# The last eight heads of a convolution as three fp32r products of split operands

**Profile.** How to read it: one execution, slowest core, us unless ns; L and a number is a source line. 1 busy time by engine, 2 the same in 40 slices (tenths; PEclk the granted TensorE clock), 3 DMA queues, 4 the chain that set the end, 5 groups by cost and what they waited for, 6 DMA issues and landing times.

```text
span 128.4 us, 1834 instructions
## 1 busy us (share of the span) xinstructions
PE 119.7 (93%) x686; PEld 100.9 (79%) x686; DVE 67.7 (53%) x170; ACT 39.6 (31%) x65; POOL 15.2 (12%) x52
## 2 busy tenths in 40 slices
PE   4549999999997899999999999999999999999991
PEld 4437578738884788888788888789999999999991
DVE  0046917888998899749299923320422422422431
ACT  0346630771941416990108096033000000000000
POOL 6003300000578810000000000000000000000000
DMA  3989993000000000000006599995169999943224
GB/s 64 158 295 399 425 392 157 0 5 3 0 0 0 0 5 0 3 0 0 0 10 209 156 281 292 289 280 211 39 221 285 364 356 373 356 171 146 82 101 144
DMA packets 10313, 20.13 MB, mean 157 GB/s; under 512 B 1922, under 2 KB 2594, under 8 KB 9890
## 3 DMA queue, kind: packets, MB, share of 16 engines
q1 hardware_dynamic: 9586, 18.91, 44.9%
q10 hardware_dynamic: 720, 1.11, 3.2%
HBM read 15.75 MB, written 5.59 MB: 166 GB/s over the span
## 4 chain that ended last, share of the span: by engine, by line
PE 79%; DVE 11%; ACT 4%; ACTq 4%; issue 1%; DVEq 0%
PE cv L736 29%; PE bank L692 7%; PE bank L694 7%; PE bank L695 7%; PE bank L679 4%; PE bank L682 3%; PE bank L685 3%; PE bank L706 2%; PE bank L708 2%; PE bank L707 2%; PE ps_h L653 2%; PE ps_h L656 2%; PE ps_h L659 2%; ACTq L285 2%; PE ps_r L671 2%; ACTq L286 1%
## 5 line engine op out<-in xcount | busy, mean ns | idle before, releaser
L736 PE MATMUL cv<-x,g 128*128 128x256 f32 (+1 forms) x248 | 37.4, 314 | 0.0
L736 PEld LDWEIGHTS cv<-x,g 128*128 128x128 f32 x248 | 35.9, 191 | 1.7
L528 DVE COPY_PREDICATED x<-mask,cv 128x512 f32<-128x512 int32 (+1 forms) x16 | 11.4, 715 | 28.6 <-PE cv L736 28.6
L692 PE MATMUL bank<-x_hi,w_hi 128*128 128x512 f32 x48 | 19.0, 396 | 0.0
L694 PE MATMUL bank<-x_hi,w_lo 128*128 128x512 f32 x48 | 18.7, 390 | 0.0
L695 PE MATMUL bank<-x_lo,w_hi 128*128 128x512 f32 x48 | 18.7, 390 | 0.0
L422 DVE TENSOR_TENSOR x_lo<-x,x_hi 128x512 fp32r<-128x512 f32 x16 | 10.9, 715 | 9.5 <-ACT x_hi L292 9.5
L337 ACT ACTIVATE x<-bank 128x512 f32<-128x512 f32 x16 | 9.6, 598 | 18.9 <-PE bank L708 17.7
L695 PEld LDWEIGHTS bank<-x_lo,w_hi 128*128 128x128 f32 x48 | 9.0, 188 | 1.9
L692 PEld LDWEIGHTS bank<-x_hi,w_hi 128*128 128x128 f32 x48 | 9.0, 188 | 1.8
L694 PEld LDWEIGHTS bank<-x_hi,w_lo 128*128 128x128 f32 x48 | 9.0, 188 | 1.8
(11 more groups left out here) (170 smaller groups left out, 142.2 us busy)
## 6 DMA issues: line engine op xcount, KB each, us to landing
g<-shifts SPq DMA_DIRECT2D x32, 256.0 KB, 5.4
y<-x SPq DMA_DIRECT2D x15, 256.0 KB, 4.2
x<-xt SPq DMA_DIRECT2D x3, 1024.0 KB, 11.0
shifts<-kpad SPq DMA_DIRECT2D x2, 640.0 KB, 4.1
w_f<-wt ACTq DMA_DIRECT2D x4, 256.0 KB, 9.7
x<-xt SPq DMA_DIRECT2D x4, 256.0 KB, 9.4
a_f<-at SPq DMA_DIRECT2D x1, 256.0 KB, 10.4
b_f<-bt SPq DMA_DIRECT2D x1, 256.0 KB, 7.2
```

Of the source, the lines that this page charges most:

```text
L528: V.copy_predicated(o, m_, ps[:, 0:nh * KB * B].rearrange("p (h f) -> p h f", h=nh))\
L692: T.matmul(bank[o][:], w_hi[:, k, P * o:P * (o + 1)], x_hi[:, t % 2, k], start=(k == 0), stop=False)
L736: last = T.matmul(acc[:, i, d:KB], g[:, q % SLOTS, h % 2, P * d:P * (d + 1)], x1(t)[:, h % ROWS, 0:KB - d], start=(d == 0), stop=(d == KB ...
```

**Starting point.**

| What | Value |
|---|---|
| time, median of 3 runs | 131.76 us (131.55 to 132.05) |
| profiled execution: its time / its span | 130.52 us / 128.4 us |
| granted TensorE clock | 1.00 |
| PE busy | 119.7 us, 93% of the span |
| weight loads (PEld) busy | 100.9 us, 79% |
| DVE busy | 67.7 us, 53% |
| ACT busy | 39.6 us, 31%, none after the 30th of 40 slices |
| share of line 736 (convolution) in the chain that ended last | 29% |
| load of one head's `g` (256 KB), issue to landing | 5.4 us median |

**Computes.**

```python
# x: (B=64, H=32, L=512), fp32
base = einsum('btd,od->bto', x, W)
logits = einsum('btd,ed->bte', x, Wr) + bias      # 8 experts, top 2, softmax -> gates
h = einsum('btd,erd->bter', x, A)
x = x + base + SCALING * einsum('bter,bte,eor->bto', h, gates, Bm)
# second layer: K (H, L) is built from 64 complex decays per head
n = 2 * L
y = irfft(rfft(x, n) * rfft(K, n)[None], n)[..., :L]      # causal convolution along L
y = y + x * D[:, None]
return x + y * (arange(L) < length[:, None])[:, None, :]
```

**Change tried.** The products of the last tile (heads 24 to 31, q = 12 to 15) are computed as three fp32r products each. ACT rounds the four blocks of `x` of the last tile and the four pairs of `g` to high parts; DVE subtracts for the low parts, one block ahead of each unit of the first tile, one pair ahead of each unit of the third. The parts of `g` lie in the tiles `w_hi`, `w_lo`, `x_hi[:, 1]`, `x_lo[:, 1]`, those of `x` in `x_hi[:, 0]`, `x_lo[:, 0]`, which the linear layer has done with by then.

```diff
+        Q_SPLIT = PER_TILE * (TILES - 1)
+
+        def split_parts(q):
+
+            i = q - Q_SPLIT
+            part = slice(2 * (i % 2), 2 * (i % 2) + 2)
+            return (w_hi[:, part], w_lo[:, part]) if i < 2 else (x_hi[:, 1, part], x_lo[:, 1, part])
 ...
             first_layer(3)
+            act.wait_ge(s_x1, KB * TILES)
+            for i in range(KB):
+                S.activation(x_hi[:, 0, i], x[:, TILES - 1, i], ACT.Copy).then_inc(s_gx_hi, 1)
+            for q in range(Q_SPLIT, H // 2):
+                act.wait_ge(s_g[q % SLOTS], 64)
+                S.activation(split_parts(q)[0], g[:, q % SLOTS], ACT.Copy).then_inc(s_gx_hi, 1)
 ...
                 for n in units_of(t):
                     h0, nh, ps = UNITS[n]
+                    if t == 0:
+                        dve.wait_ge(s_gx_hi, n + 1)
+                        V.tensor_tensor(x_lo[:, 0, n], x[:, TILES - 1, n], x_hi[:, 0, n].bitcast(F32), ALU.subtract)\
+                         .then_inc(s_gx_lo, 1)
+                    if t == TILES - 2:
+                        q = n + PER_TILE
+                        dve.wait_ge(s_gx_hi, KB + q - Q_SPLIT + 1)
+                        g_hi, g_lo = split_parts(q)
+                        V.tensor_tensor(g_lo, g[:, q % SLOTS], g_hi.bitcast(F32), ALU.subtract).then_inc(s_gx_lo, 1)
                     dve.wait_ge(s_conv, n + 1)
 ...
                         for d in range(KB):
+                            if t == TILES - 1:
+                                pe.wait_ge(s_gx_lo, KB + q - Q_SPLIT + 1)
+                                g_hi, g_lo = (v[:, h % 2, P * d:P * (d + 1)] for v in split_parts(q))
+                                x1_hi, x1_lo = (v[:, 0].rearrange("p k n -> p (k n)")
+                                                .rearrange("p (h k b) -> p h k b", h=ROWS, k=KB)[:, h % ROWS, 0:KB - d]
+                                                for v in (x_hi, x_lo))
+                                out = acc[:, i, d:KB]
+                                T.matmul(out, g_hi, x1_hi, start=(d == 0), stop=False)
+                                T.matmul(out, g_hi, x1_lo, start=False, stop=False)
+                                last = T.matmul(out, g_lo, x1_hi, start=False, stop=(d == KB - 1))
+                                continue
                             last = T.matmul(acc[:, i, d:KB], g[:, q % SLOTS, h % 2, P * d:P * (d + 1)],
                                             x1(t)[:, h % ROWS, 0:KB - d], start=(d == 0), stop=(d == KB - 1))
```

More of the change, by code:

```diff
@@ L127, in build @@
                              "s_gates", "s_hg", "s_hg_lo"))
+        s_gx_hi, s_gx_lo = (sem(n) for n in ("s_gx_hi", "s_gx_lo"))
         s_dec_in, s_turns, s_lr, s_ksb, s_sel = (sem(n) for n in ("s_dec_in", "s_turns", "s_lr", "s_ksb", "s_sel"))
```

**Forecast.** From 87.32 us on TensorE alone was taken to bound the kernel: a last-tile head goes from 1.20 us (8 loads) to 1.35 (12), so 8 heads add about 1.2 us, giving 132.9 us, range 132.2 to 134.0.

**After the run.** Run time went up by 1.6%.

| | before | after |
|---|---|---|
| time, median | 131.66 us (131.37 to 132.05, 4 runs) | 133.46 us (132.28 to 133.98, 4 runs) |
| ratio, 95% interval | | 1.0165 (1.0111 to 1.0219) |
| profiled execution: its time / its span | 130.52 / 128.4 us | 132.28 / 130.1 us |
| one head of the last tile on TensorE | 1.20 us | 1.36 us |

The kernel became slower: by 1.8 us in the median, by 1.1% to 2.2% in the ratio.

What follows compares the result with a forecast made beforehand.

Steps and rivals of the forecast that it cites:

- The strongest way to a faster time: Last tile's convolution: g_hi stays loaded for its two successive products, so 8 loads, about 1.08 us a head, total 130.8.
- The rival on the slow side: Last tile's convolution: narrow fp32r passes cost 0.23 us like 512-column ones, a head 2.8 us, total about 144; one in ten.
- The splitting stays off the chain.: ACT and DVE during the convolution: DVE's 28.6 us idle takes subtractions of 0.7 or 1.3 us per unit, delaying nothing.

**Why the prediction was right, and where a step of it missed.**

The change computes 8 of 32 heads with three fp32r products per block, whose operands ACT and DVE split, in place of one fp32 product. It was forecast to cost 1.2 us (132.9 us, range 132.2 to 134.0); it cost 1.8 us in the median (133.46 against 131.66 us).

**The main cause is the number of weight loads: 12 for a head instead of 8, which adds 1.25 us over the 8 heads.** Forecast: a 128x128 load takes 0.11 us whether fp32 or fp32r, narrow passes are bound by it, and a head goes from 8 loads in 1.20 us to 12 in 1.35. Measured: 1.36 us. With the products alone and no splitting in the kernel, a head took the same 1.36 us and the whole was 1.0 us slower (0.6 to 1.4). With the two narrow blocks' passes widened to 192 columns a head stayed at 1.36 us. With one of the three products taken out it fell to 0.905 us. The price follows the loads, each with its pass, and not the columns. It comes with the 128 columns of weights: 32 loads of 16 columns, each with its pass, start 0.03 us apart in the same kernel.

**The two types load alike.** In the changed kernel fp32r loads under passes of 192 columns or fewer start 0.11 us apart, as the fp32 ones do before under 128 and 64. The Trainium skill, "TensorE: Matmul & The Clock Gate", section "LDWEIGHTS (loading the stationary operand)", gives a load its columns divided by 1.2 in ns, 107 for 128; the trace agrees. The same page, section "Weight-path perf modes", has a fast load that comes by itself with 128 weights whose type is not FP32 and was measured there at about twice the speed; the steps of 0.11 us show nothing of it for fp32r.

**The strongest way to a faster time did not come.** It was that weights used twice in a row stay loaded. In the trace the same `g_hi` block is loaded for both of its products, at 117.83 and 117.95 us, and leaving one of them out took 0.46 us from a head.

**Narrow fp32r passes were not slower per column.** The rival on the slow side, 0.23 us for a narrow pass, was wrong: they are spaced 0.11 us, as the loads.

**The step that missed: "The splitting stays off the chain."** The prediction added up DVE's idle time (28.6 us) and compared the landing of the last pair of kernels, put at about 112 us, with the time when TensorE reads its parts, near 123. It did not ask what waits behind a subtraction. DVE takes its work in order: the subtraction for unit 12 (a unit is a pair of heads, unit 12 the first of the last tile) stands ahead of the masked copy of unit 8, and that copy frees the bank for unit 10. So this `g`, whose parts TensorE reads at about 117 us, now has to land by about 108.4 to 108.9. In one execution of the changed kernel it landed at 109.80 us and TensorE stood for 1.5 us; in another it landed at about 108.1 us and TensorE stood for none. The last pair is no safer: its rounding could begin only at 115.9 to 117.9 us in the six profiles of kernels that split, and in one of them the copy behind its subtraction was done 0.5 us before TensorE needed the bank.

**What that step cost.** The traced execution of the kernel before took 130.52 us. The one of the changed kernel with the stall fits the sum: 130.52 + 1.25 + 1.5 = 133.3 us against 133.39 measured. So does the traced one without it, whose convolution started 0.55 us late: 130.52 + 1.25 + 0.55 = 132.3 against 132.28. With the subtractions moved two units later no stall was left in the profile, and the median fell from 133.33 to 132.58 us beside the same runs of before (131.23 us), with six executions between 131.78 and 132.89 where the changed kernel's twelve ran from 131.49 to 135.64. The 0.75 us between these medians is of the expected size, but not clear of chance: the ratios of the two kernels (1.0088 and 1.0101) do not tell them apart. With the splitting alone, and all products in fp32, 8 of 10 executions were at the time of before and two took 134.04 and 135.36 us; those two were not traced. So that the splitting can stop TensorE is shown, by 1.5 us in one execution of the changed kernel; that it is what puts the median at 133.46 and not at 132.9 us is likely and not shown, since the start of the convolution moves by up to 1.2 us as well.

**What stays open:** why `g` lands at such different times, and why the convolution starts at 87.30 to 87.34 us in three of the eight profiles and at 87.87 to 88.54 in the others. In the queue of SyncE, the small write of the second half of the kernels was followed by the copy that waits for it after 2.96 us in the profile of before, 3.27 us with the products alone, and 3.8 to 6.4 us in the six profiles of kernels that split. Whether the splitting has a part in either was not tried.

**What to carry to other kernels.**

Three fp32r products in place of one fp32 product pay where the passes are wide enough to hide the loads: here 0.36 against 0.44 us for a block of 256 columns, but 0.33 against 0.22 us for 128 or 64. Count loads per block, not arithmetic, before splitting operands. Splitting those of the 256-column blocks alone would be worth 0.08 us per head by these steps, and was not tried. And when work is put into an engine's idle time, ask for every instruction behind it in the queue what it frees, and by when the new work's inputs have landed, for each piece of it.

**What the runs showed of the hardware.**

The beginning of the kernel varies by itself. Four passes over 512 columns that started at 11.47 us took 1.58 us in the chain of the changed kernel, 0.40 each; the same four took 0.92 us from 11.60 on before, though the granted clock reads 1.00 in both. The next group starts at 13.05 us and not 12.52, and these 0.53 us are nearly all of the 0.55 us by which the convolution started later. Over the eight profiles its start moved by 1.24 us, always with the start of the fifth group.

In the changed kernel the granted clock fell from 1.00 to 0.50 (2.4 to 1.2 GHz) at about 128.8 us, 1.3 us after TensorE's last product, while before it read 1.00 to the end, 2.6 us after. TensorE had nothing left to do, so it cost nothing.
